# Gates of a spectral convolution: three products of rounded parts, the sum of the gates on GpSimd, the first copy moved

## The diff under test

Each product of the gates becomes three products of rounded parts: the amplitudes and the two weights are split into a rounded part (`amp_hi`, `gate_hi`, written by ScalarE's copy) and the rest (`amp_lo`, `gate_lo`, a subtraction on VectorE), and high times high, high times low and low times high are summed in PSUM. The sum of the two gates moves from VectorE to GpSimd and is made in place; its transpose and the gain products follow one group later than before. ScalarE copies the first transposed amplitudes ahead of its last root. The weights are split once, at the start.

```diff
--- before.py
+++ after.py
@@ -83,7 +83,10 @@
         row_at = sb.at
 
         rowspec = sb("rowspec", [P, P, C])
+        work_at = sb.at
         work = sb("work", [P, 8, 512])
+        amp_hi = Place(nc, "f_", work_at)("amp_hi", [P, 2, 512], FR)
+        amp_lo = Place(nc, "f_", work_at + 6 * 2048)("amp_lo", [P, 2, 512], FR)
         edge = sb("edge", [P, 4, C])
         edge_amp = sb("edge_amp", [P, 2, C])
         dft_h, dft_o, fold_re, fold_im, ident, wh, wl, gamma, beta = (
@@ -91,6 +94,7 @@
         idft_h = sb("idft_h", [P, SPAN])
         half_w = sb("half_w", [P, 3, HALF])
         bias = sb("bias", [P, 3])
+        gate_hi, gate_lo = sb("gate_hi", [P, 2, P], FR), sb("gate_lo", [P, 2, P], FR)
         wf_hi = sb("wf_hi", [P, POS, 3, C], FR)
         wf_lo = sb("wf_lo", [P, POS, 3, C], FR)
         stats = sb("stats", [P, 2, 8, 6])
@@ -129,6 +133,7 @@
             sem("f_" + n) for n in ("wf_mixed", "wf_hi_ready", "wf_ready", "mhalf_ready"))
         x_in, y_mm, y_free = sems("f_x_in", 8), sems("f_y_mm", 4), sems("f_y_free", 4)
         folded = sem("f_folded")
+        gate_hi_ready, gate_w_ready, ampT_low = sem("f_gate_hi_ready"), sem("f_gate_w_ready"), sem("f_ampT_low")
         f_mm, sq_ready, spec_ready, ss_ready, amp_ready = (
             sem("f_" + n) for n in ("f_mm", "sq_ready", "spec_ready", "ss_ready", "amp_ready"))
         ampT_mm, ampT_ready, gate_mm, sig_ready, gsum_ready, gT_mm, gated, edge_scaled = (
@@ -311,12 +316,13 @@
                                        rowspec[:, k * HALF + 4 * g:k * HALF + 4 * g + 4, :], start=True, stop=True)
                     mm.then_inc(f_mm, 1)
 
-                for q in range(G17 + 2):
+                for q in range(G17 + 3):
                     if q < G17:
                         if q >= 2:
-                            pe.wait_ge(ampT_ready, b * G17 + (q - 1))
+                            pe.wait_ge(ampT_low, b * G17 + (q - 1))
                         if q == 0:
                             pe.wait_ge(spec_ready, b * G17 + 14)
+                            pe.wait_ge(gate_w_ready, 2)
                         if q < GROUPS:
                             pe.wait_ge(amp_ready, b * G17 + (q + 2))
                         if q == GROUPS:
@@ -328,23 +334,26 @@
                     if 1 <= q <= G17:
                         g = q - 1
                         n = 512 if g < GROUPS else 256
-                        pe.wait_ge(ampT_ready, b * G17 + (g + 1))
+                        pe.wait_ge(ampT_low, b * G17 + (g + 1))
                         if g >= 2:
                             pe.wait_ge(sig_ready, b * G17 + (g - 1))
                         if g < 2:
                             pe.wait_ge(spec_ready, b * G17 + (16 + g))
-                        for w, bank in ((wh, 2), (wl, 3)):
-                            mm = pe.matmul(ps[:, bank + 2 * (g % 2), 0:n], w[:, :], work[:, g % 2, 0:n],
-                                           start=True, stop=True)
+                        high, low = amp_hi[:, g % 2, 0:n], amp_lo[:, g % 2, 0:n]
+                        for k in range(2):
+                            out = ps[:, 2 + k + 2 * (g % 2), 0:n]
+                            pe.matmul(out, gate_hi[:, k, :], high, start=True, stop=False)
+                            pe.matmul(out, gate_hi[:, k, :], low, start=False, stop=False)
+                            mm = pe.matmul(out, gate_lo[:, k, :], high, start=False, stop=True)
                         mm.then_inc(gate_mm, 1)
-                    if q >= 2:
-                        g = q - 2
+                    if q >= 3:
+                        g = q - 3
                         pe.wait_ge(gsum_ready, b * G17 + (g + 1))
                         if g >= 2:
                             pe.wait_ge(gated, b * G17 + (g - 1))
                         for k in range(4 if g < GROUPS else 2):
                             mm = pe.transpose(ps[:, 6 + g % 2, k * P:(k + 1) * P],
-                                              work[:, 6 + g % 2, k * P:(k + 1) * P], ident[:, :])
+                                              work[:, 2 + 2 * (g % 2), k * P:(k + 1) * P], ident[:, :])
                         mm.then_inc(gT_mm, 1)
 
                 pe.wait_ge(gated, b * G17 + G17)
@@ -387,6 +396,8 @@
             act.wait_ge(consts_in, NCONST)
             act.wait_ge(wf_mixed, 11)
             act.activation(wf_hi[:, :, :, :], wf_full[:, :, :, :], ACT.Copy).then_inc(wf_hi_ready, 1)
+            for k, w in enumerate((wh, wl)):
+                act.activation(gate_hi[:, k, :], w[:, :], ACT.Copy).then_inc(gate_hi_ready, 1)
             for one in (y_free[0], y_free[2]):
                 act.sem_inc(one)
             def row_copy(b, t):
@@ -423,22 +434,22 @@
                         act.sem_inc(waited)
                     if g >= 1:
                         amplitude(g - 1)
-                amplitude(GROUPS - 1)
                 def turned(q):
                     n = 512 if q < GROUPS else 256
                     act.wait_ge(ampT_mm, b * G17 + (q + 1))
                     if q >= 2:
                         act.wait_ge(gate_mm, b * G17 + (q - 1))
-                    act.activation(work[:, q % 2, 0:n], ps[:, q % 2, 0:n], ACT.Copy).then_inc(ampT_ready, 1)
+                    act.activation(amp_hi[:, q % 2, 0:n], ps[:, q % 2, 0:n], ACT.Copy).then_inc(ampT_ready, 1)
 
                 turned(0)
+                amplitude(GROUPS - 1)
                 for g in range(G17):
                     if g + 1 < G17:
                         turned(g + 1)
                     n = 512 if g < GROUPS else 256
                     act.wait_ge(gate_mm, b * G17 + (g + 1))
                     if g >= 2:
-                        act.wait_ge(gsum_ready, b * G17 + (g - 1))
+                        act.wait_ge(gT_mm, b * G17 + (g - 1))
                     for k in range(2):
                         ins = act.activation(work[:, 2 + 2 * (g % 2) + k, 0:n], ps[:, 2 + 2 * (g % 2) + k, 0:n],
                                              ACT.Sigmoid, bias=bias[:, k:k + 1])
@@ -587,6 +598,9 @@
             dve.wait_ge(wf_hi_ready, 1)
             dve.tensor_tensor(wf_lo[:, :, :, :], wf_full[:, :, :, :], wf_hi[:, :, :, :].bitcast(FP),
                               ALU.subtract).then_inc(wf_ready, 1)
+            dve.wait_ge(gate_hi_ready, 2)
+            for k, w in enumerate((wh, wl)):
+                dve.tensor_tensor(gate_lo[:, k, :], w[:, :], gate_hi[:, k, :].bitcast(FP), ALU.subtract).then_inc(gate_w_ready, 1)
             for one in (y_free[1], y_free[3], ysum_done, *y_done):
                 dve.sem_inc(one)
             def row_copy(b, t):
@@ -611,17 +625,16 @@
                         dve.wait_ge(amp_ready, b * G17 + g)
                     dve.scalar_tensor_tensor(out=work[:, 4 + g % 2, :], in0=work[:, s, :], scalar=TINY,
                                              in1=work[:, s + 1, :], op0=ALU.max, op1=ALU.add).then_inc(ss_ready, 1)
-                for q in range(G17 + 2):
-                    if 1 <= q <= G17:
-                        g = q - 1
-                        n = 512 if g < GROUPS else 256
-                        dve.wait_ge(sig_ready, b * G17 + (g + 1))
-                        if g >= 2:
-                            dve.wait_ge(gT_mm, b * G17 + (g - 1))
-                        dve.tensor_tensor(work[:, 6 + g % 2, 0:n], work[:, 2 + 2 * (g % 2), 0:n],
-                                          work[:, 3 + 2 * (g % 2), 0:n], ALU.add).then_inc(gsum_ready, 1)
-                    if q >= 2:
-                        g = q - 2
+                for q in range(G17 + 3):
+                    if q < G17:
+                        n = 512 if q < GROUPS else 256
+                        dve.wait_ge(ampT_ready, b * G17 + (q + 1))
+                        if q >= 2:
+                            dve.wait_ge(gate_mm, b * G17 + (q - 1))
+                        dve.tensor_tensor(amp_lo[:, q % 2, 0:n], ps[:, q % 2, 0:n], amp_hi[:, q % 2, 0:n].bitcast(FP),
+                                          ALU.subtract).then_inc(ampT_low, 1)
+                    if q >= 3:
+                        g = q - 3
                         dve.wait_ge(gT_mm, b * G17 + (g + 1))
                         gate = ps[:, 6 + g % 2, :].rearrange("p (r c) -> p r c", r=4)
                         if g < GROUPS:
@@ -692,6 +705,12 @@
                 fold(0, n)
 
             def image(b, last):
+                for g in range(G17):
+                    n = 512 if g < GROUPS else 256
+                    one, other = work[:, 2 + 2 * (g % 2), 0:n], work[:, 3 + 2 * (g % 2), 0:n]
+                    pool.wait_ge(sig_ready, b * G17 + (g + 1))
+                    pool.tensor_tensor(one, one, other, ALU.add).then_inc(gsum_ready, 1)
+
                 pool.wait_ge(t_mm, b * 32 + 32)
                 pool.sem_inc(waited)
                 for t in (s_hi, s_lo):
```

## The program it belongs to

```python
f = fftshift(fft2(x))                       # per channel, over height and width
amp, phase = abs(f), angle(f)
gate_h = sigmoid(einsum('bhwc,cd->bhwd', amp, w_h) + b_h)
gate_l = sigmoid(einsum('bhwc,cd->bhwd', amp, w_l) + b_l)
mod_amp = amp * gate_h + amp * gate_l
rec = complex(mod_amp * cos(phase), mod_amp * sin(phase))
spatial = real(ifft2(ifftshift(rec)))
y = swish(conv3x3(spatial, w_f) + b_f) + x
y = layernorm(y) * gamma + beta             # then the second layer (Mamba-2 and MLP)
```

## The kernel as it stood

| | |
|---|---|
| median of three runs | 3996.38 us |
| the profiled execution | 3995.37 us, its span 3993.6 us, mean granted clock 0.979 |
| TensorE busy | 3684.2 us, 92% |
| VectorE busy | 3553.6 us, 89% |
| ScalarE busy | 3154.0 us, 79% |
| GpSimd busy | 2745.5 us, 69% |
| stretch 97 to 142 us (gates of image 0), of 45 us | TensorE 43.59, VectorE 37.41, ScalarE 30.49, GpSimd 0.00 |

### Its profile

How to read it: one execution, slowest core, us unless ns; L and a number is a source line. 1 busy time by engine, 2 the same in 40 slices (tenths; PEclk the granted TensorE clock), 3 DMA queues, 4 the chain that set the end, 5 groups by cost and what they waited for, 6 DMA issues and landing times. The chain is left out here.

```text
span 3993.6 us, 94687 instructions
## 1 busy us (share of the span) xinstructions
PE 3684.2 (92%) x32455; PEld 2736.1 (69%) x32455; DVE 3553.6 (89%) x8904; ACT 3154.0 (79%) x4936; POOL 2745.5 (69%) x2777
## 2 busy tenths in 40 slices
PE   6988898888898939999999999999999999999998
PEld 4788588668858826666666666666666666666665
DVE  6888778787877838999999999999999999999997
ACT  5446635644573538999999999999999999999997
POOL 4068128506811647888888888888888888888886
PEclk9999999999999969999999999999999999999999
DMA  2033013103300221111111111111111111111110
GB/s 99 22 113 112 12 66 132 60 12 116 118 11 31 93 68 36 40 41 43 42 39 39 39 45 41 40 39 39 41 43 42 39 39 39 45 41 40 39 39 27
DMA packets 202731, 206.18 MB, mean 52 GB/s; under 512 B 14384, under 2 KB 149296, under 8 KB 198448
## 3 DMA queue, kind: packets, MB, share of 16 engines
q1 hardware_dynamic: 202544, 203.70, 15.4%
HBM read 136.55 MB, written 67.11 MB: 51 GB/s over the span
## 5 line engine op out<-in xcount | busy, mean ns | idle before, releaser
L1444 DVE TENSOR_TENSOR g_mmat<-g_emat,g_ps 128x1024 f32<-128x1024 f32 x512 | 622.5, 1216 | 2.6 <-PE g_ps L1101 2.6
L1284 ACT ACTIVATE g_emat<-g_ps 128x1024 f32<-128x1024 f32 x512 | 496.5, 1021 | 90.0 <-PE g_ps L1129 88.6
L1387 DVE SCALAR_TENSOR_TENSOR g_acc<-g_ps,g_conv_w,g_acc 128x504 f32<-128x504 f32 (+1 forms) x768 | 561.3, 731 | 1.1 <-ACT g_tap L1252 1.0
L970 POOL TENSOR_TENSOR g_acc<-g_acc,g_tap 128x508 f32<-128x508 f32 x384 | 488.8, 1273 | 17.1 <-DVE g_acc L1387 4.7
L1126 PE MATMUL g_ps<-g_rz,g_l 128*128 128x512 f32 x1024 | 393.8, 465 | 0.0
L241 PE MATMUL f_ps<-f_s_hi,f_wf_hi 128*128 128x256 f32 x1152 | 362.6, 315 | 4.9 <-DVE f_s_lo L526 4.9
L458 ACT ACTIVATE f_s_hi<-f_ps 128x384 fp32r<-128x384 f32 x256 | 125.8, 491 | 278.7 <-PE f_ps L229 273.8
L698 POOL MEMSET f_s_hi<- 128x192 f32 x4 | 1.0, 258 | 475.8 <-PE f_ps L361 475.8
L242 PE MATMUL f_ps<-f_s_lo,f_wf_hi 128*128 128x256 f32 x1152 | 328.2, 285 | 0.0
L243 PE MATMUL f_ps<-f_s_hi,f_wf_lo 128*128 128x256 f32 x1152 | 327.8, 285 | 0.0
L1129 PE MATMUL g_ps<-g_mask_b,g_ident_b 128*128 128x512 bf16 x1024 | 311.2, 386 | 0.0
(11 more groups left out here) (194 smaller groups left out, 12314.0 us busy)
## 6 DMA issues: line engine op xcount, KB each, us to landing
f_xt<-in_x_cols SPq DMA_DIRECT2D x32, 1024.0 KB, 4.9
f_xres<-in_x SPq DMA_DIRECT2D x128, 256.0 KB, 2.9
z<-f_zout SPq DMA_DIRECT2D x128, 256.0 KB, 2.0
g_zin<-z SPq DMA_DIRECT2D x128, 256.0 KB, 2.8
g_zres<-z SPq DMA_DIRECT2D x128, 256.0 KB, 2.9
out<-g_outb SPq DMA_DIRECT2D x128, 256.0 KB, 2.0
f_wf_raw<-in_w_f SPq DMA_DIRECT2D x1, 576.0 KB, 6.7
g_wx<-in_in_proj_t SPq DMA_DIRECT2D x1, 192.0 KB, 2.5
```

The source lines that it names most:

```text
L970: pool.tensor_tensor(acc[:, j, :, 1:], acc[:, j, :, 1:], tap1[:, j, :, 0:P - 1], ALU.add).then_inc(add_p[j], 1)
L1284: act.activation(emat[:, g, :].rearrange("p (b n) -> p b n", b=2), ps[:, D_BANK[g]:D_BANK[g] + 2, :], ACT.Exp).then_inc(e_a[g], 1)
L1387: dve.scalar_tensor_tensor(out=acc[:, j, :, k:], in0=four(ps[:, bank, :])[:, :, 0:P - k], scalar=conv_w[:, j, 3 - k:4 - k], in1=acc[:, j, ...
L1444: dve.tensor_tensor(mmat[:, g, :].rearrange("p (h n) -> p h n", h=HEADS), emat[:, g, :].rearrange("p (h n) -> p h n", h=HEADS), ps[:, CB, ...
```

## Expected

VectorE was to become the bound, at 2.40 us a group. 13 steady groups at 0.19 us gave 2.5 us an image, the edges 1.3 us, together 3.8 us, 15 us in all: 3981 us, range 3973 to 3990 us.

## Timing with the edit

The kernel needs nearly the same time, 0.46% less.

The changed kernel takes 3976.47 us (median of five runs, 3975.40 to 3978.08) against 3996.38 us: ratio 0.9954, 95% interval 0.9942 to 0.9965, 20 us less. On another chip a second series gave 3975.80 us against 3993.78 us, ratio 0.9952 (0.9936 to 0.9969). The profiled execution took 3978.08 us.

The account below looks back on a forecast made before the run.

Parts of the forecast that it names:

- TensorE sets the pace before, VectorE after: Steady gate groups: TensorE's 2.60 us a group sets the pace before; VectorE's 2.38 us becomes the bound after.
- the ring of waits around a group: Gate transpose over sigmoids, copy, subtraction and products to the transpose two groups on: 4.5 us for two groups, under the bound.
- 2.40 us a group, 2.5 us an image: Steady gate groups: 2.40 us each after the change; 13 groups at 0.19 us saved give 2.5 us an image.
- The way to a slower kernel that the prediction named: GpSimd's additions stretch VectorE's 2.38 us a group to 2.77 us: 12 us lost, 4008 us; chance of slower 0.04.
- Six rounded products in 1.3 to 1.4 us, TensorE at 2.2 to 2.3 us a group: Gate products on TensorE: six rounded ones at 0.22 to 0.24 us each replace 1.72 us of full-precision products.
- 1.3 us an image at the edges: Start and end of each image's gates: earlier first copy, and last gain products without sums between, save 1.3 us.
- one 0.6 us slot of ScalarE: Start of each image's gates: the first copy starts one 0.6 us slot earlier, part of the 1.3 us edges.
- What is lost in the gates comes off the whole time: Gates, about 49 us of each of four images: nothing else runs beside them, so time saved there shortens the kernel equally.

## Review

### Why the time came out as it did

The main cause is a pair, a shorter pace and a shorter wait, and neither half gives the 20 us without the other. Between the two profiled executions the span fell by 17.6 us, and 16.5 us of that are in the gates: 8.3 us from the pace of the groups (2.60 to 2.44 us, VectorE in place of TensorE as the bound), 4.9 us in the head (from VectorE's copy of an image's edge rows to its first gain product), where TensorE waits less ahead of the first gate product, and 3.3 us in the tail (behind 13 groups of gain products). All three are sums over four images.

The early copy carries the wait: with it put back alone the changed kernel took 3990.05 and 3992.04 us in two series, the kernel before 3991.66 and 3993.78 us beside it; added alone to the kernel before it gave 3986.04 us, ratio 0.9979. The products carry the pace: with full-precision products put back it was 2.59 us again and the kernel took 3981.99 us, ratio 0.9975. The sum on GpSimd gives nothing that can be measured alone (3993.19 us, ratio 1.0005) but is what lets the products pay: with the sum back on VectorE a group took 3.01 us in the median and the kernel 4006.65 us, ratio 1.0038. It also carries the 3.3 us of the tail, which were gone with the sum back on VectorE (27.7 us, as before the change).

Point by point, as the prediction put it:

- *TensorE sets the pace before, VectorE after, and the ring of waits around a group is just short enough.* Right. With two of the six products left out, TensorE had idle time, the ring was shorter, and the group still took 2.43 us; with the sum added to VectorE it took 3.01 us.
- *2.40 us a group, 2.5 us an image.* A little too good: 2.44 us, 8.3 us over four images, 2.1 us each. The pair of gain products takes 1.83 to 1.85 us in the steady groups, not the 1.77 us read at the end of the gates before. The way to a slower kernel that the prediction named, GpSimd stretching VectorE's work by 0.39 us a group, isn't at work: with GpSimd's additions cut to 8 columns the pair still took 1.83 us, and a group at most 0.01 us less. The Trainium skill (GPSIMD Engine Reference, 1. Specifications) names contention with VectorE instructions "in a 2-port perf mode or with two SBUF inputs". The gain products and the subtraction read one input from SBUF and one from PSUM, so the second condition doesn't hold here, and the trace agrees with that; no run here shows the mode. Why the pair takes 0.06 us longer stays open.
- *Six rounded products in 1.3 to 1.4 us, TensorE at 2.2 to 2.3 us a group.* Nearly: they follow each other in 0.23 us as read, but from the first to the second pass 0.34 us, and the six span 1.50 us. It cost nothing, since VectorE was the bound.
- *1.3 us an image at the edges.* The term that was mis-sized: 2.05 us an image (4.9 us of head and 3.3 us of tail over four). The end was about right, 0.8 us against the 0.7 us left for it. The head was priced as one 0.6 us slot of ScalarE and gave 1.2 us. What the early copy changes is how long TensorE is idle, and with that, in some images, the clock of the work behind it: 3.57 us idle before, 3.03 us after, 1.84 us where no subtraction stands between copy and product. In image 2, where the clock no longer fell, the head got 1.9 us shorter; in images 0, 1 and 3, where it fell before and after, 0.8, 0.8 and 1.4 us.
- *What is lost in the gates comes off the whole time.* This step failed as a rule. It holds for the changed kernel (the rest of the program moved by 1.1 us), but not for its variant with the late copy: there a profiled execution won 9.4 us in the gates against the kernel before and lost 10.2 us elsewhere, in code that nobody changed, so that nothing was left. Two places of image 1 looked at have the same idle time as in the changed kernel (2.44 and 2.96 us) and a lower granted clock after it (0.70 against 0.83, 0.79 against 0.89). That the rest stood still in the changed kernel was luck as far as the prediction goes, since it had no term for it.

The forecast of 3981 us was thus 4.5 us too high: the pace gave a little less than forecast, the head twice as much. The prediction argued almost only the pace, and in the runs the pace without the early copy gave no measurable gain (3990.05 us against 3991.66 us). There the subtraction stands behind the late copy, and TensorE is idle for 4.3 us ahead of the first product, against 3.57 us before the change.

What stays open: why the half clock lasts longer in later places when the first copy is late. The same idle time can be followed by either level of the clock: about 3.0 us ahead of the gates was followed by a full clock in one image of the changed kernel and by half in three. The Trainium skill (TensorE: Matmul & The Clock Gate, What's actually happening) says that the gate judges activity in a window that runs on its own and isn't reset by the kernel. By that, the same idle time could count differently with where it falls, and a stage moved by a microsecond could move all later ones against the window. The traces fit this, but that a shift does it here was not tested by itself.

### What to carry to other kernels

Where a stage starts behind idle time on TensorE of the length seen here (half clock followed 2.4 to 4.3 us of it, though not always), price the restart by the granted clock after it, not by the slot that is moved: taking 1.7 us of idle time away by moving one copy alone gave 2.5 us an image in the gates. When one engine is relieved, ask which is next within some per cent, and check that the work moved off it is what buys the rest; here the sum on GpSimd was worth nothing alone and the early copy 0.2%, the rounded products and the early copy without the sum on GpSimd made the kernel slower, and all three together made 0.46%. And time a variant in ten executions before believing its one trace: the fastest execution of one variant was 5.6 us under its median.

### What the runs showed of the hardware

- Idle time of about 3.5 us on TensorE ahead of the gates was followed by half clock in all four images before the change, about 3.0 us in three of four in the changed kernel, in two of four with GpSimd nearly idle and, with four products a group, in none, about 1.8 us in none of the eight images of two kernels. So about 3 us of idle time here can go either way.
- What a restart at half clock cost in the head of the gates, in one kernel: in the changed kernel the head took 39.70 us in image 2, at full clock, and 40.76 us and 40.35 us in images 1 and 3, where it fell, so 1.1 and 0.7 us more.
- A rounded product of 512 columns took 0.23 us from start to start, a full-precision one 0.86 us (half of the 1.72 us for two), 3.7 times as much; by these spacings three rounded products in place of one would save 0.17 us (an estimate), but with 0.34 us from the first of six to the second the six spanned 1.50 us against 1.72 us, 0.11 us saved for each product replaced. The split costs work elsewhere: here a subtraction of 0.61 us a group on VectorE.
- GpSimd adds two 128 x 512 tiles in 1.28 us beside a VectorE without idle time, and with these additions nearly left out VectorE's groups were at most 0.01 us shorter.
